# Bias product, ternary step and orders changed in an attention and FFN kernel

**Trace summary.** The page is one execution under the profiler, slowest core; times in us unless marked ns, Lnnn a source line. Parts: engine busy times, 40 slices in busy tenths (PEclk is TensorE's granted clock), DMA queues, the critical chain, the costliest instruction groups (busy, mean ns, idle before and its releaser), DMA issues.

```text
span 68.7 us, 1689 instructions; the slowest of 8 cores (67.8 to 68.7 us)
## 1 busy us (share of the span) xinstructions
PE 63.1 (92%) x622; PEld 53.0 (77%) x622; DVE 44.6 (65%) x126; ACT 42.9 (62%) x94; POOL 31.7 (46%) x72
## 2 busy tenths in 40 slices
PE   3999999999996999999999989999989999999900
PEld 2777999997685579899649988998868888988800
DVE  1792623799669989549796894898977455515040
ACT  0390133869979999939539968668637888820000
POOL 6971293465583100000257600695897777770000
PEclk9999999999999999999999999999999999999997
DMA  0679999999200000000000000000000000000322
GB/s 0 200 166 218 249 300 308 349 365 344 76 0 0 5 0 14 0 0 10 0 0 0 0 5 0 0 10 0 0 0 0 0 0 0 10 0 26 127 71 82
DMA packets 4038, 5.04 MB, mean 73 GB/s; under 512 B 702, under 2 KB 3518, under 8 KB 4030
## 3 DMA queue, kind: packets, MB, share of 16 engines
q1 hardware_dynamic: 3536, 4.74, 22.6%
q10 hardware_dynamic: 494, 0.20, 1.1%
HBM read 4.41 MB, written 0.52 MB: 72 GB/s over the span
## 4 chain that ended last, share of the span: by engine, by line
PE 81%; DVE 6%; POOL 6%; issue 2%; DVEq 1%; ACT 1%; POOLq 0%
PE Q L419 11%; PE Q L187 10%; PE K L433 8%; PE K L187 4%; PE E L419 4%; PE Q L313 3%; PE Q L339 3%; POOL xh L1013 3%; PE K L388 3%; PE E L369 3%; PE E L244 3%; PE Q L244 3%; PE K L369 2%; PE Q L433 2%; PE Q L222 2%; PE E L222 2%
## 5 line engine op out<-in xcount | busy, mean ns | idle before, releaser
L1076 POOL TENSOR_TENSOR h_s<-h,h_s 128x256 f16<-128x256 f32 x16 | 11.6, 733 | 2.8 <-ACT h_s L627 2.7
L419 PE MATMUL Q<-x_tr,ffn_q 128*128 128x256 f16 x96 | 11.3, 273 | 0.0
L419 PEld LDWEIGHTS Q<-x_tr,ffn_q 128*128 128x128 f16 x96 | 9.4, 99 | 1.1
L187 PE MATMUL Q<-fill 128*128 128x256 bf16 x40 | 7.3, 365 | 1.2 <-POOL fill L1079 1.2
L865 DVE SCALAR_TENSOR_TENSOR ffn_q<-ffn_raw,fhalf,ffn_sign 128x1024 f16<-128x1024 f32 x6 | 7.7, 1285 | 0.0
L187 PEld LDWEIGHTS Q<-fill 128*128 128x128 bf16 x40 | 5.2, 131 | 2.9 <-POOL fill L1079 1.2
L876 DVE SCALAR_TENSOR_TENSOR h<-ha,h_down,Q 128x256 f32<-128x256 f32 x12 | 5.6, 478 | 2.5 <-ACT ha L621 2.4
L627 ACT CAST h_s<-h 128x256 f16<-128x256 f32 x16 | 6.3, 399 | 1.0 <-DVE h L876 1.0
L433 PE MATMUL K<-ffn_q,h_s 128*128 128x256 f16 x48 | 6.7, 273 | 0.0
L621 ACT ACTIVATE ha<-Q,silu_scale 128x256 f32<-128x256 f32 x12 | 5.7, 474 | 1.3 <-PE Q L419 0.4
L1071 POOL TENSOR_TENSOR nm<-nmax,nm 128x16 bf16<-128x16 f32 x4 | 0.8, 219 | 11.3 <-DVE nm L806 11.3
(11 more groups left out here) (170 smaller groups left out, 138.3 us busy)
## 6 DMA issues: line engine op xcount, KB each, us to landing
ffn_raw<-in_wu SPq DMA_DIRECT2D x1, 1024.0 KB, 9.2
ffn_raw<-in_wg SPq DMA_DIRECT2D x1, 1024.0 KB, 11.4
ffn_raw<-in_wd SPq DMA_DIRECT2D x1, 1024.0 KB, 13.8
out<-y SPq DMA_DIRECT2D x4, 128.0 KB, 2.2
x_sb<-in_x SPq DMA_DIRECT2D x1, 256.0 KB, 5.5
w_sb<-in_wq SPq DMA_DIRECT2D x1, 256.0 KB, 5.6
wo_sb<-in_wo SPq DMA_DIRECT2D x1, 256.0 KB, 13.7
x_sb<-in_x SPq DMA_DIRECT2D x1, 128.0 KB, 2.4
```

Source lines behind the costliest of these rows:

```text
L187: mm(o[:, 0:L], fill[:, 0:P], fill[:], start=True, stop=True)
L419: last = mm(o[:, u * L:(u + 1) * L], ffn_q[:, u, c * FE + e * P:c * FE + (e + 1) * P], x2_tr[:, b, c, s, :], start=(c + s == 0), stop=(c + ...
L1076: g.tensor_tensor(h_s[:, b, e, 1, :], h32[:, n % NHB, :], h_s[:, b, e, 0, :], ALU.subtract).then_inc(S[f"h_lo{b}"], 1)
```

**Timings so far.**

| | before |
|---|---|
| time, median of 3 runs | 70.52 us (70.46 to 70.55) |
| profiled execution, its own time | 70.43 us |
| its span on the slowest core (core 3) | 68.7 us |
| spans of the 8 cores | 67.8 to 68.7 us |
| TensorE busy | 63.1 us (92%), 622 products |
| VectorE busy | 44.6 us (65%) |
| ScalarE busy | 42.9 us (62%) |
| GpSimd busy | 31.7 us (46%) |

**Task.**

```python
# x: 16 sequences of 256 tokens, 256 wide
# first layer, on layernorm(x), added to x
imp = (gelu(x @ W1 + b1) @ W2 + b2)[..., 0]            # importance of each token
idx = sort(top_k(imp, 64))                             # 64 keys are kept
k, v = split(x[idx] @ Wkv);  q = x @ Wq                # 16 query heads, 4 key heads of 16
q, k = rotary(q), rotary(k, idx)
attn = softmax(where(idx > token, -1e9, q @ k.T / 4)) * sigmoid(imp[idx])
x = x + (attn @ v) @ Wo
# second layer, on layernorm(x), added to x
scale = mean(abs(W)) + 1e-8
ternary(W) = clip(round(W / scale), -1, 1) * scale     # for W_up, W_gate, W_down, 1024 x 256
x = x + (silu(x @ ternary(W_up).T) * (x @ ternary(W_gate).T)) @ ternary(W_down).T
```

**Patch.** The importance bias is added by a product behind those of `x` and the weights, tile by tile, where it stood ahead of them for all four tiles at once. The fillers go from 20 + 18 at the start to 14 + 9 + 1, and from 15 + 7 + 2 later to 9 + 3 + 3 + 2 + 2 + 2. The ternary step is split in two: GpSimd writes the compare as f16, and VectorE takes the minimum of two f16 tensors. The orders of the calls change on all four engines.

```diff
             def importance_weights(busy=0):
...
-                for b in seqs:
-                    for t in tiles:
-                        mm(ps_all[b][t][:, QKV:WALL], small_sb[:, 1:2].to_broadcast([P, P]), id_f[:, 0:HID], start=True, stop=True)
-            def keys_values_hidden(b, t):
+            def keys_values_hidden(b, t, busy=0):
+                keep_busy(ps_all[b][t], busy)
...
                 for c in range(NC):
-                    last = mm(o, x_tr[:, b, c, t * P:(t + 1) * P], w_sb[:, c, D:WALL], start=False, stop=(c == NC - 1),
-                              skip_group_check=True)
-                last.then_inc(S[f"hid_done{b}"], 1)
+                    mm(o, x_tr[:, b, c, t * P:(t + 1) * P], w_sb[:, c, D:WALL], start=(c == 0), stop=False, skip_group_check=True)
+                if b + t == 0:
+                    pe.wait_ge(S["small_in"], 16)
+                mm(ps_all[b][t][:, QKV:WALL], small_sb[:, 1:2].to_broadcast([P, P]), id_f[:, 0:HID], start=False, stop=True,
+                   skip_group_check=True).then_inc(S[f"hid_done{b}"], 1)
```

TensorE's order, its first part:

```diff
-            warm_up(20)
-            x_transpose(0, 0, busy=18)
+            warm_up(14)
+            x_transpose(0, 0, busy=9)
+            x_transpose(0, 1, busy=1)
             importance_weights()
-            x_transpose(0, 1)
             keys_values_hidden(0, 0)
...
             scores_by_query(0)
+            importance_row(1)
             query_transpose(1, 0)
-            importance_row(1)
-            ffn_totals(0, 2)
-            query_transpose(1, 1)
-            max_transpose(0, busy=15)
+            ffn_totals(0, 2, busy=9)
             scores_by_key(0)
+            max_transpose(0)
+            query_transpose(1, 1, busy=3)
             subtract_maxima(0)
-            gather(1)
-            attend(0, 0, 0, busy=7)
+            gather(1, busy=3)
+            attend(0, 0, 0)
```

ScalarE, in the part with the sums and signs of the FFN weights:

```diff
-            x_copy(1, 1)
             rank_sign(0, 1)
             gelu(1, 0)
             value_copy(0, 1)
+            x_copy(1, 1)
+            ffn_abs_sum(0)
             gelu(1, 1)
             query_copy(0, 0)
-            ffn_abs_sum(0)
...
-            ffn_sign_of(0)
+            warm_table(1, ACT.Exp)
             max_copy(0)
-            warm_table(1, ACT.Exp)
```

VectorE:

```diff
             def ffn_ternary(n, c):
                 dve.wait_ge(S["f_sign"], n + 1)
+                dve.wait_ge(S["f_above"], n * NC + c + 1)
                 s = slice(c * FE, (c + 1) * FE)
-                v.scalar_tensor_tensor(ffn_q[:, n, s], ffn_raw[:, n, s], fhalf[:, n:n + 1], ffn_sign[:, n, s], ALU.is_gt, ALU.min
-                                       ).then_inc(S[f"f_q{n}"], 1)
+                v.tensor_tensor(ffn_q[:, n, s], ffn_q[:, n, s], ffn_sign[:, n, s], ALU.min).then_inc(S[f"f_q{n}"], 1)
...
             maxima(0, 0)
+            maxima(0, 1)
+            max_parts(0, 0)
+            max_parts(0, 1)
             ffn_thresholds(0, 2)
-            max_parts(0, 0)
-            maxima(0, 1)
-            max_parts(0, 1)
```

The six `ffn_ternary` calls also come later in VectorE's order. GpSimd:

```diff
+            def ffn_above(n, c):
+                pool.wait_ge(S["f_thr"], 1 if n < 2 else 2)
+                s = slice(c * FE, (c + 1) * FE)
+                g.tensor_scalar(ffn_q[:, n, s], ffn_raw[:, n, s], fhalf[:, n:n + 1], 1.0, ALU.is_gt, ALU.mult).then_inc(S["f_above"], 1)
...
             max_low(0, 0)
             max_low(0, 1)
+            ffn_above(0, 0)
+            ffn_above(0, 1)
+            ffn_above(1, 0)
+            ffn_above(1, 1)
             max_low(1, 0)
             max_low(1, 1)
+            ffn_above(2, 0)
+            ffn_above(2, 1)
             minus_mean2(0, 0)
```

More of the change, by code:

```diff
@@ L130, in build @@
                   "id_b_set key_of_set sel_set head_of_set "
-                  "f_sum f_dve f_tot f_scale f_rec f_silu f_thr f_sign f_q0 f_q1 f_q2 y_scale_set").split():
+                  "f_sum f_dve f_tot f_scale f_rec f_silu f_thr f_sign f_above f_q0 f_q1 f_q2 y_scale_set").split():
             S[n] = ctx.enter_context(nc.semaphore(n))
@@ L446, in _ @@
             importance_row(0)
-            x_transpose(1, 1)
             queries(0, 1)
             keys_values_hidden(1, 0)
-            keys_values_hidden(1, 1)
+            x_transpose(1, 1)
             query_transpose(0, 0)
             queries(1, 0)
+            keys_values_hidden(1, 1)
             gather(0)
@@ L470, in _ @@
             attend(0, 1, 0)
+            ffn_totals(2, 3, busy=2)
             out_transpose(0, 0)
@@ L473, in _ @@
             attend(0, 1, 2)
-            ffn_totals(2, 3)
+            attend(0, 1, 3)
+            scores_by_key(1)
+            max_transpose(1)
+            out_transpose(0, 1)
             out_project(0, 0)
[L476 to L479, removed]
             subtract_maxima(1)
-            out_project(0, 1)
+            out_project(0, 1, busy=2)
             attend(1, 0, 0)
@@ L485, in _ @@
             attend(1, 0, 3)
-            x2_transpose(0, 0)
-            attend(1, 1, 0, busy=2)
+            x2_transpose(0, 0, busy=2)
+            attend(1, 1, 0)
             x2_transpose(0, 1)
@@ L491, in _ @@
             attend(1, 1, 2)
+            attend(1, 1, 3)
             out_project(1, 0)
             up_gate(0, 0)
-            attend(1, 1, 3)
+            out_transpose(1, 1)
             up_gate(0, 1)
+            out_project(1, 1)
             up_gate(0, 2)
-            out_transpose(1, 1)
+            x2_transpose(1, 0)
             up_gate(0, 3)
-            x2_transpose(1, 0)
-            out_project(1, 1)
             up_gate(0, 4)
             up_gate(0, 5)
+            x2_transpose(1, 1)
             up_gate(0, 6)
             up_gate(0, 7)
-            x2_transpose(1, 1)
-            down(0, 0)
-            down(0, 1)
             up_gate(1, 0)
@@ L515, in _ @@
             up_gate(1, 7)
+            down(0, 0)
+            down(0, 1)
             down(0, 2)
@@ L648, in _ @@
             value_copy(0, 1)
+            x_copy(1, 1)
+            ffn_abs_sum(0)
             gelu(1, 1)
             query_copy(0, 0)
-            ffn_abs_sum(0)
             query_copy(0, 1)
+            value_copy(1, 0)
             gate_tanh(1)
-            value_copy(1, 0)
             ffn_abs_sum(1)
             value_copy(1, 1)
+            query_copy(1, 0)
             rank_sign(1, 0)
             rank_sign(1, 1)
-            ffn_sign_of(0)
+            warm_table(1, ACT.Exp)
             max_copy(0)
-            warm_table(1, ACT.Exp)
             exps(0, 0)
@@ L665, in _ @@
             exps(0, 3)
-            query_copy(1, 0)
             query_copy(1, 1)
             ffn_abs_sum(2)
+            ffn_sign_of(0)
             out_copy(0, 0)
@@ L676, in _ @@
             exps(1, 3)
-            warm_table(2, ACT.Silu)
+            ffn_sign_of(2)
             x2_high(0, 0)
@@ L680, in _ @@
             out_copy(1, 0)
-            ffn_sign_of(2)
+            warm_table(2, ACT.Silu)
             silu(0, 0)
+            out_copy(1, 1)
+            silu(0, 1)
             hidden_high(0, 0)
-            silu(0, 1)
-            out_copy(1, 1)
+            hidden_high(0, 1)
             silu(0, 2)
+            x2_high(1, 0)
             silu(0, 3)
-            hidden_high(0, 1)
             hidden_high(0, 2)
-            x2_high(1, 0)
+            silu(0, 4)
             hidden_high(0, 3)
-            silu(0, 4)
             silu(0, 5)
             hidden_high(0, 4)
+            x2_high(1, 1)
             silu(0, 6)
-            x2_high(1, 1)
             hidden_high(0, 5)
@@ L913, in _ @@
             rotary(0, 1)
-            pick_keys(0, 0)
             rank_equal(0, 1)
             importance(1, 0)
+            pick_keys(0, 0)
             pick_keys(0, 1)
-            importance(1, 1)
             rotary(1, 0)
             key_block(0)
+            importance(1, 1)
+            value_block(0)
             rotary(1, 1)
-            value_block(0)
             maxima(0, 0)
+            maxima(0, 1)
+            max_parts(0, 0)
+            max_parts(0, 1)
             ffn_thresholds(0, 2)
-            max_parts(0, 0)
-            maxima(0, 1)
-            max_parts(0, 1)
             rank_equal(1, 0)
@@ L930, in _ @@
             pick_keys(1, 0)
+            pick_keys(1, 1)
             hidden_scales()
-            pick_keys(1, 1)
-            ffn_ternary(0, 0)
             key_block(1)
             value_block(1)
-            ffn_ternary(0, 1)
             normalise(0, 0)
@@ L940, in _ @@
             max_parts(1, 0)
+            ffn_thresholds(2, 3)
             max_parts(1, 1)
-            ffn_thresholds(2, 3)
             normalise(0, 1)
+            result_scale()
+            ffn_ternary(0, 0)
             residual(0, 0)
+            residual(0, 1)
+            ffn_ternary(0, 1)
+            normalise(1, 0)
             ffn_ternary(1, 0)
[L946 to L949, removed]
             x2_low(0, 0)
             x2_low(0, 1)
+            ffn_ternary(1, 1)
+            normalise(1, 1)
             residual(1, 0)
             hidden(0, 0)
-            normalise(1, 1)
```

(10 more changed lines are left out.)

**Predicted.** The prediction took TensorE to bound the kernel, working 63.1 of 68.7 us. Its terms, 2.1 + 0.3 - 0.8 = 1.6 us, took 70.52 to 68.9 us, range 67.9 to 70.3; faster 0.84, the same 0.04, slower 0.12.

**Effect.** The edit cost 16.7% of the run time.

| | before | after |
|---|---|---|
| time, median | 70.53 us (70.46 to 70.84, 4 runs) | 82.41 us (82.00 to 82.71, 4 runs) |
| ratio | | 1.167 (95% interval 1.160 to 1.174) |
| span of the slowest core | 68.7 us | 80.9 us |
| mean granted clock, by core | 0.992 to 1.000 | 0.893 to 0.934 |
| GpSimd busy | 31.7 us | 51.7 us |

A forecast was written before the change was run, and what follows sets the result against it.

The forecast's parts named there:

- should take an estimated 1.5 us, 9 us in all: GpSimd's six compares of the ternary step: 1.5 us each for 1,024 elements, from tensor_scalar's 0.31 and 0.56 us.
- The rival: Compares slowed beside VectorE to 2.4 us hold back second maxima and normalisations; TensorE at first slow pace: 71.2 us; slower 0.12.
- ... of which most fits where GpSimd waited 11.3 us for maxima: GpSimd's list: most of the compares' 9 us was to fit into its 11.3 us of waiting for maxima.
- The front: TensorE's first fillers, 24 rather than 38 ahead of both tiles' first transposes: end near 6.0 us, 2.1 us earlier.
- The allowance of 0.8 us for new waits: TensorE's new order: 0.8 us of new waits, taken off the gains.
- the sum: Whole kernel: 2.1 us from first fillers plus 0.3 from later ones, less 0.8 for new waits: 1.6 us gained.
- The VectorE step: VectorE's ternary step of 1.28 us should shrink by half; off TensorE's path except for GpSimd's normalisation beside it.

**Why the prediction was wrong.**

**Main cause.** The prediction was 68.9 us; the kernel took 82.41, against 70.53 before. The cause is the price of the compare on GpSimd: 3.70 us for 1,024 elements a partition, 22.2 us for the six, ahead of work that TensorE waits for. With an add in its place, same tiles and types, one took 1.12 us and the kernel 73.8 us. The split of the ternary step put alone into the kernel before took 82.2 us.

**The step that failed: "should take an estimated 1.5 us, 9 us in all".** This is the time of one and of six compares on GpSimd, and they took 3.70 and 22.2 us. The estimate was a line through two GpSimd operations of 64 and 256 elements that add and multiply. For arithmetic that line was even too high (1.12 us). It was applied to another operation, `is_gt`, of which the trace had no row on GpSimd. The Trainium skill, GPSIMD Engine Reference, section Engine selection, says of elementwise adds, products and maxima that GpSimd does those with one input at roughly line rate. The add's 1.1 ns an element, beside the 1.25 ns of VectorE's own ternary step (1.28 us), agrees; the compare took 3.6 ns.

**The rival named a slower compare, but for the wrong reason.** It had 2.4 us each, from contention with VectorE (the 0.9 us that a normalisation had lost beside VectorE's step, added to 1.5 us), and 71.2 us. On the slowest core the compares took 3.697 to 3.769 us, also while VectorE did nothing at all (34 to 36 us). What would be held back it named rightly: the second sequence's maxima and the normalisations. Contention does exist here, but for other work: GpSimd's inverse deviation and normalisation took 1.52 and 1.59 us beside VectorE's step with two inputs, 0.55 and 0.56 alone. That agrees with the Trainium skill, SBUF — State Buffer, section Who interferes with whom: a VectorE instruction with two SBUF inputs contends with a GpSimd one that reads SBUF.

**"... of which most fits where GpSimd waited 11.3 us for maxima".** This step fell with the first. By the estimate, four compares would have ended near 28.4 us, before the second maxima were ready near 32 us, and with the add they did (26.7 us). At 3.7 us they ended at 37.2 us, and TensorE stood idle for 4.1 us until the maxima's subtraction behind them was done; two more held the first sequence's normalisations until 45 us. The transpose of the second of these normalised tiles (the second x2 transpose) began at 48.3 us rather than 39.75 us: 8.5 us of the loss. An estimate that fits into a gap holds nothing up; two and a half times that, in a list that keeps its order, holds up everything behind it.

**The clock was missed as a term.** The prediction let TensorE work on at its first slow pace only in its rival, and only for having fewer fillers at the start. In fact the slowest core's granted clock was 1.00 up to TensorE's idle stretch of 4.1 us and fell to 0.50 within it, and once more at 47 us, after 1.6 us of waiting for a normalisation, until 57 us. The first fall is hidden behind GpSimd's compares. The second is not: behind the second x2 transpose the kernel took 32.6 us to its end, and 28.9 us before the change. With fillers in the two waits, and compares unchanged, the clock stayed at 0.995 to 1.00 on every core of the two fastest executions and the kernel took about 78.1 us. So both ways the clock's share is about 4 us. That TensorE kept its clock while fillers kept it at work agrees with the Trainium skill, TensorE: Matmul & The Clock Gate, section What's actually happening: the throttled state is the default, and activity releases it.

**The front was right in direction, and worth nothing at the end.** The prediction forecast that TensorE is through its first fillers 2.1 us earlier; its first transpose began 1.6 us earlier (6.1 rather than 7.7 us, medians of the cores). By the first maxima about 1 us was left of it (18.7 rather than 19.65 us). The cores on which the second sequence's rows landed late were late there too: VectorE took the rows up at 6.96 us on one core and at 9.17 us on another, and their maxima began at 18.1 and 20.0 us. At the second x2 transpose nothing was left: with the add and a filled wait that transpose came at 39.8 us, as before, and the kernel took 70.3 us, ratio 0.998 (0.994 to 1.001). The allowance of 0.8 us for new waits was too small; the orders' net worth is nil even with a cheap GpSimd step, where the sum had 1.6 us.

**The VectorE step** halved as forecast (1.28 to 0.69 us, medians), and that is worth something in the new order: with the single step back on VectorE and its wait filled the kernel took 72.4 us, 2.0 us more than with the add and the minimum. What makes these 2 us was not tried. On core 0 of both traces, 0.5 us of them are there when the projection ahead of the second x2 transpose ends (36.5 against 36.0 us), and 1.4 us at that transpose (41.25 against 39.83 us): GpSimd's inverse deviation takes 1.5 rather than 0.55 us and its normalisation 1.6 rather than 1.0 us. Further on the chain of waits runs through VectorE, two of its ternary steps included, where with the add it stays on TensorE.

In sum: 82.4 to 73.8 us is the compare against the add, with the clock that its longer waits cost. 73.8 to 70.3 us is the clock after a 1.3 us wait. The rest, 70.3 us with the add and fillers against 70.4 us for the kernel before in the same session, is no difference.

**What to carry to other kernels.**

Price a moved operation by a row of that operation on that engine; a row of the same instruction with another arithmetic doesn't carry over, and if there is none, time one before the order is built around it. When a change opens a wait on TensorE, count the wait and then the half clock behind it: here 12 fillers in a wait of 1.3 us were worth 3.5 us. A microsecond won at the front is worth what is left of it at the next operation whose inputs don't move.

**What the hardware showed.**

- GpSimd's tensor_scalar with `is_gt` and then `mult`, f32 to f16, took 3.70 us for 128x1024; with `add` and then `mult` 1.12 us.
- Three VectorE operations were held up beside the quick operation and not beside the slow one: while the adds ran, VectorE's mask took 1.07 us, and its two tiny scale products 0.87 and 1.06 us; while the compares ran these took 0.37, 0.15 and 0.16 us. The compare can hold VectorE up too: with the split alone in the kernel before, two minima that began 0.1 us behind the start of a compare took 1.53 us, where the median of the changed kernel's minima was 0.69 us.
- A wait of 1.3 us for TensorE was followed, in work with many small products around it, by a fall of the clock to 0.50 a microsecond later, for six to seven microseconds; with 12 fillers in it the clock stayed at 1.00. Waits of 0.8 us near 21 us, and one of 1.0 us near 8 us (with the VectorE step and the filled wait), were followed by none. In the kernel before the longest wait after the start was 0.6 us.
